# Order of the first steps on VectorE, GpSimd and the load queue in a four-layer transformer kernel

### What does this kernel compute?

```python
x = x + _layernorm(_L0_attn_ref(_layernorm(x), Wq, Wk, Wv, Wf, g_norm_w, Wo))    # gated slots, layer "g"
x = x + _layernorm(_L0_ffn_ref(_layernorm(x), gate_w, ..., sb2))                 # 8 experts + shared, layer "m"
x = x + _layernorm(_L1_attn_ref(_layernorm(x), W_qkv, b_qkv, W_out, b_out))      # softmax attention, layer "s"
x = x + _layernorm(_L1_ffn_ref(_layernorm(x), W_r, W_k, W_v, mu_r, mu_k))        # channel mix, layer "c"

def _L0_attn_ref(x, Wq, Wk, Wv, Wf, g_norm_w, Wo):      # H = 4 heads, M = 64 slots
    q, k, v = swish(x @ Wq), swish(x @ Wk), x @ Wv
    f = log_sigmoid(x @ Wf) / 8
    s = 1 - exp(f)
    # per token: hk = hk * exp(f) + k s^T; p = softmax(q hk / sqrt(K)); hv = hv * exp(f) + s v^T; o = p hv
    o = o * rsqrt(mean(o * o) + eps) * g_norm_w
    return o @ Wo
```

### What does the change do?

Four places of the order lists move; no instruction is added, removed or altered.

- SyncE: the second sequence's load goes ahead of the weights of layer g.
- GpSimd: the zero fills of `g0.own0` (q_own, p_own) go ahead of the first square root (`g0.ni`); the one-hot table `m0.set` goes from ahead of it to behind `g0.qs`.
- VectorE: `g0.set` goes behind the first normalising, and `g0.wo` (scaling of w_o) behind `g1.ni`.

```diff
     "sync": """
-        x0.load g0.load x1.load m0.load m0.hot s0.load c0.load s0.sp s0.lr0 s0.lr1 s0.ms0 s0.ml0 s0.ms1 s1.sp s0.ml1
+        x0.load x1.load g0.load m0.load m0.hot s0.load c0.load s0.sp s0.lr0 s0.lr1 s0.ms0 s0.ml0 s0.ms1 s1.sp s0.ml1
...
     "gpsimd": """
-        x0.set g0.set m0.set g0.ni g0.own0 g1.ni g0.own1 g0.qs g1.qs g0.to0 g0.to1 g0.no s0.set s0.set1 m0.ni g1.to0
+        x0.set g0.set g0.own0 g0.ni g1.ni g0.own1 g0.qs m0.set g1.qs g0.to0 g0.to1 g0.no s0.set s0.set1 m0.ni g1.to0
...
     "vector": """
-        x0.set g0.set g0.ni g0.wo g0.si g1.ni g1.si g0.qs g0.zf0 g0.zf1 g0.gl g0.ks g0.wr0 g0.wr1 g1.zf0 g0.mA0 g0.mA1
+        x0.set g0.ni g0.si g0.set g1.ni g0.wo g1.si g0.qs g0.zf0 g0.zf1 g0.gl g0.ks g0.wr0 g0.wr1 g1.zf0 g0.mA0 g0.mA1
         s0.set g0.S g1.qs g1.ks g1.zf1 g0.mA2 g0.dL0 g0.mA3 g1.gl g0.dL1 g0.pk0 g0.pk1 g0.dL2 g0.dL3 g1.wr0 g0.pk2
```

### What did one profiled run look like?

One profiled execution on the slowest core, in us unless ns is written; L12 is line 12 of the kernel. 1 busy time (PEld: TensorE's weight loads), 2 busy tenths in 40 slices (PEclk: granted clock), 3 DMA queues, 4 the chain that ended last, 5 costly groups with the idle time before them and its releaser, 6 DMA issues.

```text
span 367.5 us, 5372 instructions; the slowest of 8 cores (355.0 to 367.5 us)
## 1 busy us (share of the span) xinstructions
PE 304.4 (83%) x1826; PEld 169.0 (46%) x1826; DVE 260.2 (71%) x634; ACT 173.9 (47%) x266; POOL 109.1 (30%) x115
## 2 busy tenths in 40 slices
PE   6479699999989899999992694899797999999041
PEld 2236499788864443754752442343231333435030
DVE  6834664768967887759854399899794988562924
ACT  1076544213416554457671050476574677888030
POOL 7740210021541767445543043151011011120211
PEclk9799856999979899999999599599998999999756
DMA  5642100000000000000054100023320000000000
GB/s 117 143 117 60 23 0 1 2 4 1 2 0 0 3 1 0 2 1 0 3 139 103 78 23 4 0 88 99 87 77 5 2 3 5 1 4 0 29 2 29
DMA packets 15307, 11.56 MB, mean 31 GB/s; under 512 B 5610, under 2 KB 14653, under 8 KB 14704
## 3 DMA queue, kind: packets, MB, share of 16 engines
q1 hardware_dynamic: 15280, 11.21, 11.7%
HBM read 8.93 MB, written 2.20 MB: 30 GB/s over the span
## 4 chain that ended last, share of the span: by engine, by line
PE 54%; DVE 14%; SPq 10%; DMA 10%; issue 4%; ACT 4%; POOL 3%; DVEq 0%; POOLq 0%; ACTq 0%
PE psum L688 8%; PE psum L1052 7%; SPq L363 7%; PE psum L1022 6%; PE psum L1038 6%; DMA max_scratch<-sa_max_parts 4%; DMA sa_k_rows<-parts_scratch 4%; PE psum L708 3%; PE psum L1443 3%; DVE me_hidden L784 2%; PE psum L1452 2%; PE psum L1477 2%; PE psum L1467 2%; PE psum L1487 2%; PE psum L696 1%
## 5 line engine op out<-in xcount | busy, mean ns | idle before, releaser
L1108 DVE TENSOR_REDUCE sa_maxima<-psum 128x1 f32<-128x512 f32 x128 | 80.4, 682 | 23.3 <-PE psum L1022 23.2
L982 ACT ACTIVATE sa_probs<-psum 128x1024 f32<-128x1024 f32 x64 | 62.3, 1024 | 35.9 <-PE psum L1038 35.5
L688 PE MATMUL psum<-me_xn_t,weights_up 128*128 128x512 f32 (+1 forms) x104 | 54.3, 641 | 0.1
L1022 PE MATMUL psum<-sa_k_rows,sa_q_rows 125*128 125x512 bf16 x128 | 41.7, 405 | 11.3 <-DMA sa_k_rows<-parts_scratch 10.1
L616 POOL TENSOR_TENSOR me_weighed<-me_both,me_w_sb 128x512 f32<-128x512 f32 (+1 forms) x26 | 36.0, 1384 | 42.1 <-DVE me_both L776 30.1
L1038 PE MATMUL psum<-sa_q_rows,sa_k_rows 128*128 128x512 bf16 x128 | 38.2, 400 | 8.7 <-DMA sa_q_rows<-max_scratch 8.6
L1052 PE MATMUL psum<-sa_probs,sa_v_one 128*32 128x512 f32 x256 | 34.3, 618 | 0.7 <-ACT sa_probs L982 0.7
L708 PEld LDWEIGHTS psum<-weights_down,me_hidden 128*128 128x128 f32 (+1 forms) x208 | 27.7, 205 | 8.7 <-DVE me_hidden L784 4.8
L708 PE MATMUL psum<-weights_down,me_hidden 128*128 128x128 f32 (+1 forms) x208 | 29.8, 294 | 1.3 <-DVE me_hidden L784 1.3
L1022 PEld LDWEIGHTS psum<-sa_k_rows,sa_q_rows 125*128 125x128 bf16 x128 | 11.6, 102 | 40.1 <-DVE sa_maxima L1108 18.8
L784 DVE SCALAR_TENSOR_TENSOR me_hidden<-me_tanh,me_weighed 128x512 f32<-128x512 f32 (+1 forms) x26 | 25.3, 985 | 5.1 <-PE psum L708 2.1
(11 more groups left out here) (256 smaller groups left out, 502.8 us busy)
## 6 DMA issues: line engine op xcount, KB each, us to landing
sa_q_rows<-parts_scratch SPq DMA_DIRECT2D x12, 192.0 KB
sa_k_rows<-parts_scratch SPq DMA_DIRECT2D x12, 192.0 KB
parts_scratch<-sa_parts SPq DMA_DIRECT2D x4, 384.0 KB, 2.6
weights_up<-in_L_ffn_w SPq DMA_DIRECT2D x2, 704.0 KB
weights_down<-in_L_ffn_w SPq DMA_DIRECT2D x1, 704.0 KB
x_res<-in_L_attn_x SPq DMA_DIRECT2D x2, 256.0 KB, 3.5
out<-x_res SPq DMA_DIRECT2D x2, 256.0 KB, 2.3
weights_bias_qk<-in_L_attn_b_qkv SPq DMA_DIRECT2D x16, 0.1 KB, 2.0
```

The costliest lines, as they stand in the source:

```text
L688: pe.matmul(ps[0:size[n], :], up[k][:, n * P:n * P + size[n]], xn_t[:, g % 2, :], start=True, stop=True)\
L982: act.activation(probs[:, unit % UNITS, n % 4, :, :], c.banks.pair_at("s", "b", n, g), ACT.Exp)\
L1022: pe.matmul(claim(), q_rows[half % SLOTS][0:MAX_ROW, h % HALF, j * P:(j + 1) * P], k_rows[half % SLOTS][0:MAX_ROW, h % HALF, :], start=Tru ...
L1108: dve.tensor_reduce(maxima[:, g % 2, n:n + 1], c.banks.at("s", "a", n, g), AX.X, ALU.max)\
```

### How fast was the old version?

| of the profiled execution | value |
|---|---|
| span of the slowest core (5) | 367.5 us, of 355.0 to 367.5 over the cores |
| median of the timed runs | 370.47 us (the profiled execution has no time of its own beside its span) |
| busy PE / DVE / ACT / POOL | 304.4 / 260.2 / 173.9 / 109.1 us |
| DMA of x_res (256 KB), issue to landing | 3.5 us median |
| chain that ended last, over the whole span | PE 54%; DVE 14%; SPq 10%; DMA 10% |
| the same chain, 0 to 60 us | SPq L363 43.5%; PE psum L1443 12.2% |
| last issue of weights_bias_qk, and its landing | 36.29 us, 1.52 us later |

### What happened to the run time?

Change in run time: +3.5%.

The kernel with the change takes 384.71 us (381.49 to 385.96, 4 runs) against 369.86 us (369.17 to 371.47, 4 runs): a ratio of 1.0348, 95% interval 1.028 to 1.0415. It is slower by 14.9 us, and the forecast was 372.3 us with a range up to 377.

What follows compares the result with a forecast made beforehand. The prediction took VectorE's constants and normalising, then the load queue, to bound the first 40 us. It summed 370.5 + 1.8 us for the late one-hot table to about 372.3 us, range 367 to 377.

Steps and rivals of the forecast that it cites:

- the clock as an even risk: TensorE at half speed over 50 to 60 us: 8 us less gives 4 us, 366 us; longer costs as much.
- the 5 us lead: Sequence 0: xn ready near 8.5 us instead of 13.4, so projections, gates and masks come about 5 us earlier.
- the late table: One-hot table behind q_own ends at 26.1 us; load queue waits about 2 us, attention weights land near 39.6: +1.8 us.
- The first projections: Start of sequence 0 on TensorE: projections come about 5 us earlier, with xn ready near 8.5 us.
- VectorE's idle time ahead of the attention weights: Before the state of sequence 0, VectorE's wait until the weights arrive grows from 2.7 to some 8 us.
- the lead was worth nothing: The load queue issues without a pause until the attention weights, so the earlier projections gain nothing at the end.

### Why was the prediction wrong?

**The main cause.** The kernel became slower by 14.9 us, 384.71 against 369.86, chiefly because TensorE's granted clock fell to 0.81 on all eight cores between 14 and 15 us and stayed at or below it until 172 to 174 us (in the profiled execution and, by the mean clocks, two of the other three; in the fourth one pair of cores stayed above). With 2 instead of 16 warm-up matmuls, and everything else as after the change, the first projections run at half clock, 0.81 appears on no core, and the kernel takes 372.55 us: 12.2 us of the loss are gone by the medians, 9 of 12.9 us by the ratios to the kernel before. The rest is the one-hot table that the load queue waits for. With the table early and 2 warm-up matmuls the time is 369.80 us, that of before. In the kernel before with only GpSimd's list changed, the clock and the time go together from run to run: five runs with one to three pairs of cores near 0.84 took 378.22 to 382.8 us, the sixth, with none, 372.0.

**What sets it off.** The change lets TensorE go from the 16 warm-up matmuls over 0.97 us of idle time into the transposes and projections, at full clock on all cores; before, 5.9 us of idle time lay there and the first projection ran at half rate (2.04 instead of 1.10 us for its two matmuls). In the kernel after, holding VectorE back, so that this gap is 5.13 us again, keeps all cores off 0.81 with all 16 warm-up matmuls. The other way round, the kernel before with 40 warm-up matmuls, no order changed, took 379.99 us, with two cores at 0.81. Over the eight profiled executions a pair of neighbouring cores fell exactly where both had done the first projection at full rate, 10 pairs of 10 and 0 of the 22 others; this is a pattern read off afterwards, not tested alone. What quantity the chip measures isn't shown: from 24 us on, the cores of the kernel before are busy at full clock too and don't fall. Nor is the kernel before safe from it: in one of its 20 runs whose clocks are on record beside the experiments it took 378.41 us, with cores 0 to 3 at mean clocks of 0.829 to 0.868.

The Trainium skill, "TensorE: Matmul & The Clock Gate", section "Seeing it yourself", describes a peak-current limiter that takes a die to 13/16 of the clock (0.8125) once three of its cores run dense matmuls, and holds it while the load lasts. The level agrees with the 0.81 of the rows. Two things differ, and the measurement decides: pairs of cores fell alone here, with the other pair of their die at 1.00 or 0.50 and never at 0.81, and the clock came back near 173 us while TensorE went on 24.86 us busy in the 25 us from 175 on.

**The step that failed: the clock as an even risk.** The prediction named the clock as its strongest way to the other side, but as a half-speed stretch at 50 to 60 us that may end sooner or later, worth 4 us either way. It added nothing to the sum for it and never asked what the 5 us lead does to TensorE's state: it closes the gap behind the warm-up. The half-speed stretch that it did name grew longer: on the slowest core it lasted 17.1 us before the change (43.7 to 60.7) and 23.9 us after it (39.7 to 63.6). That was the smaller matter: 6.8 us more at half of full speed are worth 3.4 us at most, an estimate, and in the run with 2 warm-up matmuls the four cores that had it until 62 us or later took 367.4 to 369.8 us, the four that left it before 50 us 361.1 to 365.8.

**The step that was mis-sized: the late table.** The prediction put the table's end at 26.1 us, a wait of 2 us in the queue and +1.8 us in time. The end came at 26.54, so that was nearly right, though the queue stood still for it for 5.1 us (21.44 to 26.56), as the transfers ahead of it were out sooner than before: the copies went out at 26.56 instead of 24.16, and VectorE's wait for the attention weights ended at 40.05 instead of 37.83, 2.2 us later on the slowest cores. So the term that was too small is the +1.8 us: in time it cost some 3.6 us with 16 warm-up matmuls and 4.5 us with 2, by the ratios with the table moved back alone. Two reasons can be seen in the traces, neither tested alone. Before, the cores did not all get the weights at the same time (34.59 to 37.97 us); after, they all do at 40.05 to 40.84. And the half-speed stretch behind that wait is longer with the table late, with 16 warm-up matmuls 20.5 to 23.9 us on the six cores that have it in full against 17.1 to 20.5 with the table early; 3.4 us less of it at 0.50 instead of 0.81 is worth 1.3 us, an estimate.

**The steps that held.** The first projections came 5.66 us earlier (forecast about 5), VectorE's idle time ahead of the attention weights grew to 9.56 us (forecast some 8), and the lead was worth nothing: with the table early, 2 warm-up matmuls and no 0.81, the ratio to before was 0.9985 (0.9929 to 1.0041). The four xn instructions take 1.11 us with GpSimd idle and took 3.86 beside its fill. That fits the Trainium skill, "SBUF — State Buffer", section "Who interferes with whom": a VectorE tensor_scalar can enter a mode in which it and GpSimd block each other for whole instructions.

### What carries over to other kernels?

Before an engine's work is pulled earlier, find the wait that ends last behind it (here a transfer queue that issues without a pause until the weights of a later layer are in) and ask which other queue waits for what was pushed back; a lead that ends at such a wait is worth nothing, and a later end of the queue is paid for (here 2.2 us later, some 4 us in time). Look at TensorE's state where idle time is removed: an idle gap that lets the clock fall to half just ahead of the first dense matmuls may be what keeps all cores from being held below full clock for far longer. Compare the granted clock core by core, and the duration of one known matmul, before any explanation by instructions.

### What did the runs show of the hardware?

- There is a level of the granted clock between the two usual ones, 0.81. It came on 3.9 to 5.3 us behind the start of projections at full rate, on pairs of cores (0 and 1, 2 and 3, and so on), and ended 158.3 to 159.5 us later each time, the same for both cores of a pair, with stretches at 0.50 in between: after the change it held from between 14.2 and 14.5 us until between 172.5 and 173.1 us, in the kernel before with 40 warm-up matmuls from 19.5 and 19.6 until 178.9 and 179.1 us, although TensorE stayed fully busy over its end.
- Cores of one execution differ by it: in that run core 3 took 378.3 us at a mean clock of 0.843 and core 1 took 363.5 us at 0.912.
- More warm-up matmuls can cost time: 14 fewer made the kernel after the change 12.2 us faster (372.55 against 384.71), and 24 more made the kernel before about 9 us slower (379.99 against 370.88).
